# A fused FFN, attention, FFN kernel: the ramp's order, rounding squares and weight transposes are rearranged

### What does this kernel compute?

```python
def fp4_quant_dequant(x):            # blocks of 16
    scale = jnp.maximum(jnp.max(jnp.abs(xb), axis=-1, keepdims=True) / 6.0, 1e-12)
    idx = jnp.searchsorted(_MID, jnp.abs(xb / scale))
    return (_GRID[idx] * jnp.sign(xb / scale) * scale).reshape(shape)

def ffn(x):                          # w_gate, w_up: 352 x 128, w_down: 128 x 352
    h = jax.nn.silu(fp4_linear(x, w_gate)) * fp4_linear(x, w_up)
    return fp4_linear(h, w_down)     # fp4_linear quantises both operands, then x @ w.T

x = x + 0.5 * ffn(layernorm(x))
x = x + causal_attention(layernorm(x), W_q, W_k, W_v)
x = x + 0.5 * ffn(layernorm(x))
```

### What does the change do?

The weights' squares go to PSUM (`b_u` for gate and up, `b_d` for down) and no longer to SBUF. The ramp's row tiles 0, 1 and 2 take their squares from `b_x`, with both additions on VectorE. The gate and up weights are transposed into `b_s`, those of down into `b_d`. Gate waits for the first weight copy and up for the second, where gate waited for both. Seven 128 x 128 float32 products into `b_g` are put on TensorE after the first row quotient. The order of the stages in the ramp is another one, and the waits on the weight copies move with it.

```diff
@@ -37,6 +37,7 @@
     WC = F // WR
     PAIRS = 2
     AHEAD = 5
+    AWAKE = 7
     assert D == P and T == 4 and WR * WC == F and T * NB + 1 == 33 and 2 * FB == 44
 
     x_v = x.rearrange("b (t p) d -> p (b t) d", p=P)
@@ -72,7 +73,6 @@
         w_down_scale = sb("w_down_scale", [P, 3, WC * NB])
         w_inv = sb("w_inv", [P, 3, WC * NB])
         w_v4 = sb("w_v4", [P, 3, 512])
-        w_sq = sb("w_sq", [P, 3, 512], BF16)
         w_sum = sb("w_sum", [P, 3, 512])
         w_q4 = sb("w_q4", [P, 3, 512])
         wguT = sb("wguT", [P, 2, F])
@@ -198,6 +198,9 @@
         s_att = sem("attention_done")
         s_out = sem("stored")
 
+        def w_sq(m):
+            return b_u[:, m, :] if m < 2 else b_d
+
         class LayerNorm:
 
 
@@ -261,44 +264,45 @@
             first_rows(0, "scales")
             weights("square", 0)
             weights("quantise", 1)
+            first_rows(0, "rounding")
+            weights("quotient", 1)
+            weights("keep awake")
+            first_rows(0, "grid")
+            weights("square", 1)
             weights("round", 0)
-            weights("quotient", 1)
-            first_rows(0, "rounding")
             weights("rescale", 0)
-            weights("square", 1)
-            first_rows(0, "grid")
+            first_rows(0, "transpose")
             weights("turn", 0)
-            first_rows(1, "normalise")
             weights("copy", 0)
             weights("round", 1)
-            first_rows(0, "transpose")
-            weights("quantise", 2)
+            first_rows(1, "normalise")
             weights("rescale", 1)
-            weights("quotient", 2)
             weights("turn", 1)
             weights("copy", 1)
+            first(0, 0, False, (0,))
             first_rows(1, "scales")
+            weights("quantise", 2)
+            first_rows(1, "rounding")
+            weights("quotient", 2)
+            first(0, 0, False, (1,))
+            first_rows(1, "grid")
+            weights("square", 2)
+            first(0, 0, False, (2,))
             first_rows(2, "statistics")
-            weights("square", 2)
             weights("round", 2)
-            first_rows(1, "rounding")
+            weights("rescale", 2)
+            weights("turn", 2)
             first_rows(2, "normalise")
-            first_rows(1, "grid")
-            first(0, 0, False, (0,))
-            weights("rescale", 2)
+            weights("copy", 2)
+            weights("qk")
             first_rows(2, "scales")
-            first(0, 0, False, (1,))
-            weights("turn", 2)
-            weights("copy", 2)
-            first(0, 0, False, (2,))
-            first_rows(3, "statistics")
-            weights("qk")
-            first_rows(2, "rounding")
             weights("qk product")
             first(1, 1, False, (0,))
-            first_rows(3, "normalise")
+            first_rows(2, "rounding")
+            first_rows(3, "statistics")
             first(1, 1, False, (1,))
             first_rows(2, "grid")
+            first_rows(3, "normalise")
             first(1, 1, False, (2,))
             loop(eng, first, 2, B - 3, 2)
 
@@ -542,12 +546,11 @@
                 def part(m, stage):
                     if base > 0:
                         return
-                    if stage == "statistics":
+                    if stage == "normalise":
                         inv_std(ffn_norm, m, m == 0)
                     elif stage == "scales":
+                        pool.wait_ge(s_xsum, m)
                         x_quotient(m, m % 2)
-                    elif stage == "rounding":
-                        x_add_magic(m)
                     elif stage == "grid":
                         if m >= 2:
                             pool.wait_ge(s_xT, m - 1)
@@ -571,17 +574,17 @@
             def w_square(m):
                 act.wait_ge(s_wv, m + 1)
                 n = F if m == 2 else WC * D
-                s.activation(w_sq[:, m, 0:n], w_v4[:, m, 0:n], ACT.Square, scale=ROUND_SQUARE ** 0.5).then_inc(s_wsq, 1)
+                s.activation(w_sq(m)[:, 0:n], w_v4[:, m, 0:n], ACT.Square, scale=ROUND_SQUARE ** 0.5).then_inc(s_wsq, 1)
 
             def w_copy(m):
                 act.wait_ge(s_wT, m + 1)
                 if m < 2:
-                    s.activation(wguT[:, m, :], b_g[:, m, 0:F], ACT.Copy).then_inc(s_wcopy, 1)
+                    s.activation(wguT[:, m, :], b_s[:, m, 0:F], ACT.Copy).then_inc(s_wcopy, 1)
                 else:
 
-                    s.activation(wdT[:, 0:FC - 1, :], b_s[:, 0, 0:(FC - 1) * P].rearrange("p (c n) -> p c n", n=P),
+                    s.activation(wdT[:, 0:FC - 1, :], b_d[:, 0:(FC - 1) * P].rearrange("p (c n) -> p c n", n=P),
                                  ACT.Copy, scale=0.5).then_inc(s_wcopy, 1)
-                    s.activation(wdT[0:FLAST, FC - 1, :], b_s[0:FLAST, 0, (FC - 1) * P:FC * P],
+                    s.activation(wdT[0:FLAST, FC - 1, :], b_d[0:FLAST, (FC - 1) * P:FC * P],
                                  ACT.Copy, scale=0.5).then_inc(s_wcopy, 1)
 
             def x_normalise(n, b, par, some=range(T)):
@@ -636,7 +639,7 @@
             def h_square(n, j, bank):
                 act.wait_ge(s_hv, n + 1)
                 if bank == "weights":
-                    act.wait_ge(s_wcopy, 4)
+                    act.wait_ge(s_wcopy, 2)
                 elif bank == "scores":
                     act.wait_ge(s_exp, 4 * B)
                 else:
@@ -682,7 +685,7 @@
                                 x_square(base + x1[0])
                     if 1 in parts:
                         if x1 and not start:
-                            x_round_number(base + x1[0], 4 + x1[0])
+                            x_round_number(base + x1[0], x1[0] + 1)
                         if pair(2 * k - 3):
                             h_copy(2 * g - 3, False)
                         if pair(2 * k - 1):
@@ -765,7 +768,7 @@
                     if i == 0 and ahead(k - 4):
                         x_scales(B + b - 4)
                         x_square(B + b - 4)
-                        x_round_number(B + b - 4, 3 + b - 3)
+                        x_round_number(B + b - 4, b - 3)
                     if i == 1 and ahead(k - 2):
                         act.wait_ge(s_xv, B + b - 3)
                         x_normalise(B + b - 2, b - 2, k % 2, (0, 1))
@@ -784,8 +787,7 @@
                         x_normalise(m, m, m % 2)
                     elif stage == "rounding":
                         x_scales(m)
-                        x_square(m)
-                        x_round_number(m, m + 1)
+                        x_square_in_bank(m)
                 return part
 
             run_layers(act, ffn(0), rows(0), att_step, ffn(B), rows(B), weights)
@@ -821,11 +823,11 @@
             def w_round(m):
                 n = F if m == 2 else WC * D
                 dve.wait_ge(s_wsq, m + 1)
-                v.scalar_tensor_tensor(w_sum[:, m, 0:n], w_sq[:, m, 0:n], ROUND_BASE, w_v4[:, m, 0:n],
+                v.scalar_tensor_tensor(w_sum[:, m, 0:n], w_sq(m)[:, 0:n], ROUND_BASE, w_v4[:, m, 0:n],
                                        ALU.add, ALU.add).then_inc(s_wround, 1)
                 dve.wait_ge(s_wround, 2 * m + 1)
 
-                v.scalar_tensor_tensor(w_v4[:, m, 0:n], w_sq[:, m, 0:n], ROUND_BASE, w_sum[:, m, 0:n],
+                v.scalar_tensor_tensor(w_v4[:, m, 0:n], w_sq(m)[:, 0:n], ROUND_BASE, w_sum[:, m, 0:n],
                                        ALU.add, ALU.subtract).then_inc(s_wround, 1)
 
             def moments(norm, n, b, start):
@@ -1064,7 +1066,9 @@
                         x_down(m)
                         x_inverse(m)
                     elif stage == "grid":
-                        x_take_magic(m)
+                        x_add_square(m)
+                        dve.wait_ge(s_xsum, m + 1)
+                        x_take_square(m)
                 return part
 
             run_layers(dve, ffn(0), rows(0), att_step, ffn(B), rows(B), weights)
@@ -1079,18 +1083,24 @@
                 pe.wait_ge(s_wq4, m + 1)
                 if m < 2:
                     for c in range(WC):
-                        last = t_.transpose(b_g[:, m, c * WR:(c + 1) * WR], w_q4[0:WR, m, c * D:(c + 1) * D],
+                        last = t_.transpose(b_s[:, m, c * WR:(c + 1) * WR], w_q4[0:WR, m, c * D:(c + 1) * D],
                                             ident[0:WR, 0:WR])
                 else:
                     for c in range(FC):
                         r = P if c < FC - 1 else FLAST
-                        last = t_.transpose(b_s[0:r, 0, c * P:(c + 1) * P], w_q4[:, m, c * P:c * P + r], ident[:, :])
+                        last = t_.transpose(b_d[0:r, c * P:(c + 1) * P], w_q4[:, m, c * P:c * P + r], ident[:, :])
                 last.then_inc(s_wT, 1)
 
             def weights(piece, m=0):
                 if piece == "turn":
                     w_transpose(m)
+                elif piece == "keep awake":
+
+                    pe.wait_ge(s_xv, 1)
```

(11 more changed lines are left out.)

### Where does the old version spend its time?

One profiled execution on the slowest core, in us unless ns is written; L12 is line 12 of the kernel. 1 busy time (PEld: TensorE's weight loads), 2 busy tenths in 40 slices (PEclk: granted clock), 3 DMA queues, 4 the chain that ended last, 5 costly groups with the idle time before them and its releaser, 6 DMA issues.

```text
span 280.8 us, 5202 instructions
## 1 busy us (share of the span) xinstructions
PE 239.2 (85%) x1423; PEld 180.2 (64%) x1423; DVE 222.4 (79%) x561; ACT 183.7 (65%) x416; POOL 210.9 (75%) x281
## 2 busy tenths in 40 slices
PE   0038789999999999999999999969699899899984
PEld 0024467777877769877777766855378568668673
DVE  3986999999999967427777897558999898988770
ACT  2546776776777555765568987775567757755651
POOL 5778797977979997445657799436788898896591
PEclk9999999999999999999999999999799999999998
DMA  5800000000000000000000000000000110011012
GB/s 160 244 0 1 1 1 2 0 1 0 0 0 2 0 1 2 0 0 4 1 2 1 4 0 0 2 1 1 0 2 4 35 37 24 18 37 34 6 37 75
DMA packets 7390, 5.21 MB, mean 19 GB/s; under 512 B 262, under 2 KB 6598, under 8 KB 7366
## 3 DMA queue, kind: packets, MB, share of 16 engines
q1 hardware_dynamic: 7366, 4.93, 6.2%
HBM read 2.83 MB, written 2.10 MB: 18 GB/s over the span
## 4 chain that ended last, share of the span: by engine, by line
PE 30%; POOL 24%; DVE 18%; issue 18%; ACT 5%; POOLq 1%; DVEq 0%; ACTq 0%
PE b_d L1171 6%; POOL hq L481 5%; PE b_s L1209 4%; PE b_g L1131 4%; PE b_u L1139 3%; DVE hid L867 3%; POOL h_v L470 3%; PE b_g L1235 3%; POOL resid L489 3%; POOL x_sum L458 2%; POOL xq L463 2%; DVE h_ngrid L918 2%; DVE ffn_norm_stats L836 2%; POOL late_xq L463 2%; POOL x_v L450 2%
## 5 line engine op out<-in xcount | busy, mean ns | idle before, releaser
L1131 PE MATMUL b_g<-wguT,xqT 128*128 128x352 f32 x128 | 46.2, 483 | 8.4 <-ACT hqT L652 4.5
L470 POOL TENSOR_TENSOR h_v<-hid,h_inv 128x704 f32<-128x704 f32 x32 | 44.4, 1388 | 11.2 <-DVE h_inv L889 10.9
L1171 PE MATMUL b_d<-wdT,hqT 128*128 128x128 f32 (+1 forms) x384 | 51.8, 277 | 0.8 <-ACT hqT L652 0.7
L481 POOL TENSOR_TENSOR hq<-h_ngrid,h_nscale 128x352 f32<-128x352 f32 x64 | 49.4, 794 | 1.7 <-DVE h_ngrid L918 1.5
L1171 PEld LDWEIGHTS b_d<-wdT,hqT 128*128 128x128 f32 (+1 forms) x384 | 47.2, 191 | 3.9 <-ACT hqT L652 1.0
L1139 PE MATMUL b_u<-wguT,xqT 128*128 128x352 f32 x128 | 46.1, 484 | 0.8 <-DVE hid L867 0.7
L652 ACT ACTIVATE hqT<-b_g 128x384 f32<-128x384 f32 x64 | 28.1, 487 | 13.7 <-PE b_g L1152 13.6
L1131 PEld LDWEIGHTS b_g<-wguT,xqT 128*128 128x128 f32 x128 | 22.3, 193 | 21.2 <-ACT hqT L652 7.3
L867 DVE TENSOR_TENSOR hid<-sg,b_u 128x704 f32<-128x704 f32 x32 | 27.7, 865 | 8.8 <-PE b_u L1139 7.6
L1139 PEld LDWEIGHTS b_u<-wguT,xqT 128*128 128x128 f32 x128 | 24.0, 198 | 14.5 <-DVE hid L867 3.3
L590 ACT ACTIVATE xn<-resid,ffn_norm_nmean_rstd,ffn_norm_rstd 128x128 f32<-128x128 f32 (+1 forms) x64 | 26.8, 484 | 8.3 <-POOL ffn_norm_nmean_rstd L436 8.3
(11 more groups left out here) (109 smaller groups left out, 467.7 us busy)
## 6 DMA issues: line engine op xcount, KB each, us to landing
out<-resid SPq DMA_DIRECT2D x8, 256.0 KB, 2.3
resid<-L_attn_x SPq DMA_DIRECT2D x2, 256.0 KB, 3.9
w_gate_raw<-L_ffn_w_gate SPq DMA_DIRECT2D x1, 176.0 KB
w_up_raw<-L_ffn_w_up SPq DMA_DIRECT2D x1, 176.0 KB
w_down_raw<-L_ffn_w_down SPq DMA_DIRECT2D x1, 176.0 KB, 5.1
qkv_raw<-L_attn_W_q SPq DMA_DIRECT2D x1, 64.0 KB, 8.1
qkv_raw<-L_attn_W_k SPq DMA_DIRECT2D x1, 64.0 KB, 3.7
qkv_raw<-L_attn_W_v SPq DMA_DIRECT2D x1, 64.0 KB, 3.8
```

Source lines behind the costliest of these rows:

```text
L470: g.tensor_tensor(h_v4[:, j, :].rearrange("p (n k) -> p n k", k=BLOCK), hid[:, j, :, :].rearrange("p t (n k) -> p (t n) k", k=BLOCK), h_in ...
L481: g.tensor_tensor(hq[:, j, t, 0:F].rearrange("p (n k) -> p n k", k=BLOCK), h_ngrid[:, j, t * F:(t + 1) * F].rearrange("p (n k) -> p n k", ...
L1131: last = t_.matmul(b_g[:, t, 0:F], xqT[:, par, c * P:(c + 1) * P], wguT[:, 0, :], start=True, stop=True)
L1171: last = t_.matmul(at, hqT[0:r, t, c * P:(c + 1) * P], wdT[0:r, c, :], start=not start and c == 0, stop=(c == FC - 1))
```

### How fast was the old version?

| what | value |
| --- | --- |
| median of 3 runs | 283.27 us |
| profiled execution, its time | 282.6 us |
| its span in the trace | 280.8 us |
| TensorE matmul busy | 239.2 us (85%) |
| VectorE busy | 222.4 us (79%) |
| GpSimd busy | 210.9 us (75%) |
| ScalarE busy | 183.7 us (65%) |

### What happened to the run time?

The kernel now needs 2.3% more time.

The changed kernel takes 289.74 us (median of 4 runs, 288.51 to 290.00) beside 283.29 us before: a ratio of 1.0228, 95% interval 1.0210 to 1.0245. It is 6.45 us slower.

What follows compares the result with a forecast made beforehand. The prediction took VectorE, busy 13.40 of 14.00 us behind the ramp, to pass on nearly whole what it loses there: of a 2 to 3.5 us delay it took 2.2, so 283.3 + 2.2 = 285.5 us, range 282.0 to 288.0.

Steps and rivals of the forecast that it cites:

- the loss sits in VectorE's idle time and its work stays even: In the ramp: VectorE saves some 2.5 us of work against 2.1 us added, but idles for late row tiles.
- squares in PSUM make the rounding passes short: In the ramp: slow VectorE passes beside GpSimd, such as 1.42 us over 512 columns, fall to about 0.65 us.
- the first hidden product comes near 22 us: In the ramp: first hidden product starts near 22 us instead of 28.1; woken TensorE does gate and up in 1.45 us.
- VectorE idles about 4.0 us for tile 2 and about 3 us for tile 1: In the ramp: VectorE idles about 4.0 us near 28 to 32 us, about 3 us near 16 to 19 us.
- the second hidden product starts near 33.4 us: In the ramp: queued behind tile 2's scales, the second hidden product starts near 33.4 us, not 31.60.
- by the fourth hidden product the delay is 2 to 3.5 us, of which 2.2 us reach the end: Late in the ramp: 2 to 3.5 us delay, tile 3's statistics coming late; 2.2 us taken for the end.
- TensorE stays slow at gate and up, loss about 4 us: In the ramp: alternative case where TensorE stays slow at gate and up, losing about 4 us; no separate chance given.

Runs made afterwards that it cites:

- the kernel with tile 2's normalise moved: Changed kernel with tile 2's normalise right behind its statistics, ahead of the third weight's round and rescale: 287.08 us, ratio 1.0123 against the kernel before.

### Why the direction was right and the size too small

The prediction was that the kernel would take 285.5 us, 2.2 us more than before, since VectorE would stand idle for rows whose normalising comes too late. It took 289.74 us, 6.45 us more.

The main cause of the 6.45 us is the new order of the ramp's stages: it puts the normalising of the later row tiles behind the weights, and VectorE, which has no slack behind the ramp, stands idle for it. With the order of the kernel before and every other part of the change kept, the kernel took 282.44 us instead of 289.74, 0.34% (0.19% to 0.49%) under the kernel before. With tile 2's statistics and normalise put early again it took 285.68 us (4.1 us back), and with tile 3's as well 284.51 us (another 1.2 us). So by the medians 5.3 us of the order's 7.3 us are these two tiles; in the profiles, from the end of the first row tile's quotient on GpSimd to the fifth hidden product (VectorE's product of gate and up, one for each half sequence), these two tiles are 3.9 of 6.1 us. The last 2.1 us, between 284.51 and 282.44 us, was not taken apart by a run. With tiles 2 and 3 early VectorE's waits add up to 6.1 us (3.1 for tile 1's normalise, 2.1 for a late and slow up of tile 1, 0.9 for the square of the down weights), with the old order to 4.7 us.

Point by point:

- **That the loss sits in VectorE's idle time and its work stays even**: right. The forecast was 2.5 us less work against 2.1 us more; between the first row quotient and the fifth hidden product VectorE was busy 30.54 us before and 30.47 us after, while the stretch grew from 35.29 to 41.57 us.
- **That squares in PSUM make the rounding passes short**: right. A pass over 512 columns took 0.69 us while GpSimd was at work, against 1.42 us with squares in SBUF. By the Trainium skill's page "GPSIMD Engine Reference", section "1. Specifications", VectorE and GpSimd share their SBUF interfaces and get in each other's way where a VectorE instruction has two SBUF inputs; the trace agrees, as the 1.42 us pass had two inputs in SBUF and the 0.69 us pass one of them in PSUM. Which of the two engines is slowed differs from pass to pass, as the last section shows.
- **That the first hidden product comes near 22 us**: 1.3 us too early. It came at 23.32 instead of 28.10 us. The seven 128 x 128 products did speed TensorE up, but it fell back during a pause: the first gate took 2.40 us and the first up 2.07, where the forecast had 1.45 us each. That lateness reached the second hidden product whole. With the seven products left out the kernel took 290.30 us, which the runs don't tell from 289.74; in the profiles the first hidden product then came 1.0 us later, counted from the quotient, and the second 1.0 us later too.
- **That VectorE idles about 4.0 us for tile 2 and about 3 us for tile 1**: right, measured 4.26 and 3.15 us.
- **That the second hidden product starts near 33.4 us**: 34.66 us. The forecast put 11.4 us between the first and the second, and it was 11.34 us; the error is the first one's 1.3 us.
- **That by the fourth hidden product the delay is 2 to 3.5 us, of which 2.2 us reach the end**: this is the step that failed; the mechanism was right and this term mis-sized. The delay was 4.80 us at the fourth, 5.90 us at the fifth, and 5.91 us at the last one. The 5.90 us add up as follows:
  - 1.8 us at the second hidden product, as forecast (33.4 against 31.60 us).
  - 1.26 us more there, since the first one came late at the slow rate. The prediction kept the slow clock as a case of its own and left it out of this sum.
  - 1.09 us up to the third. VectorE's idle time is TensorE's too: the granted clock fell to 0.50, and gate and up of tile 1 took 2.55 and 2.18 us. With TensorE kept busy through the pause the two took 1.35 us each and 0.54 us of the 1.09 went; the kernel took 288.41 us, 1.3 us less. The other 0.55 us is argued from the trace: tile 3's statistics (1.2 us of VectorE) stand here, which before were done ahead of the second.
  - 0.65 us up to the fourth, also argued from the trace: rounding tile 1 is two passes of 0.69 us on VectorE there, before one of 0.81 us.
  - 1.10 us up to the fifth. VectorE waits 1.00 us for tile 3's normalise, and with tile 3's statistics and normalise moved forward 1.07 us of it went; the kernel took 1.2 us less. The prediction named tile 3's statistics but stopped its walk at the fourth hidden product, one short of where tile 3 binds.

  Besides, the prediction took a low value of its own 2 to 3.5 us for the end, as if some of it would be made good, though it had noted itself that VectorE was busy 13.40 of 14.00 us there: the 5.90 us of the fifth hidden product were 5.91 us at the last.
- **The case "TensorE stays slow at gate and up, loss about 4 us"** was the nearest of the cases but still 2.4 us short. Its condition was largely met, as the first gate and up took 2.40 and 2.07 us; the terms behind the second hidden product were missing in it as well.

### What carries over to other kernels?

When in-order engines share one list of stages, moving a stage forward moves all the others back: for each engine, ask which short stage now stands behind a long chain of the other engines, and walk the list until every moved stage has been waited for, not just to the first loss. Where the bottleneck engine has no slack behind the ramp, count its idle time: here the first result came 4.8 us sooner, but the new order put 11.3 us between it and the second, where it had been 3.5 us. And look at what TensorE does behind a new pause: here gate and up ran at the lower clock, 2.0 us longer together, of which 0.5 us showed in VectorE's next start.

Starts of single executions also need a common origin: the first row quotient began between 10.25 and 11.81 us in the eight profiles, which is more than some of the effects looked for.

### What did the runs show of the hardware?

- The clock column of the kernel before reads 1.00 from 21 to 27 us, while its eight gate and up records took 2.68 and 2.55 us for four. In the kernel after, records of that length, such as 2.55 us for four at 35.64 us, stand in windows that read 0.50. So 1.00 near the start of these traces does not show that TensorE ran at full speed; the length of equal records does.
- Seven 128 x 128 products took 3.33 us (14 records of 0.24 us, against 0.12 us each for the records of the extra products at 27.7 us in the kernel with TensorE kept busy: 2.84 us for 24). The row transposes right behind them were still slow (1.12 us for four, against 0.66 us for the next such group), the weights' transposes behind those fast: four of 88 rows took 0.53 us against 0.82 us before. After a pause from 16.5 to 18.6 us the granted clock read 0.50 from 20 us, in the middle of a busy gate. So the gain of waking TensorE lasted for two groups of transposes. It did not come every time: in the profile of the kernel with tile 2's normalise moved, the same seven products were followed by transposes at 0.85 us and a first gate of 2.62 us, no faster than without any products (0.85 and 2.62 us). The Trainium skill's page "TensorE: Matmul & The Clock Gate", section "What's actually happening", says that the array passes between two clock states by how busy it has lately been; the trace agrees, with granted clocks of 0.50 and 1.00 in windows that lie wholly in one state.
- With 29 idle products placed in the pause the granted clock stayed at 1.00 and gate and up took 1.35 us each, though VectorE's work was the same (30.36 against 30.47 us): here the extra products held the clock, and 1.3 us by the medians was all that came of it.
- Where a VectorE pass with two inputs in SBUF met a GpSimd instruction, the one that began second took longer. From the kernel before:

```profile
16.80 0.68 DVE L824 SCALAR_TENSOR_TENSOR w_sum<-w_sq,w_v 128x512 f32<-128x512 bf16 x1
16.96 1.44 POOL L463 TENSOR_TENSOR xq<-x_ngrid,x_nscale 128x512 f32<-128x512 f32 x1 [0.62 <-DVE x_ngrid L894]
17.51 1.43 DVE L828 SCALAR_TENSOR_TENSOR w_v<-w_sq,w_sum 128x512 f32<-128x512 bf16 x1
```

  The first pass began ahead of GpSimd's instruction and took 0.68 us, and GpSimd's took 1.44 us, where it takes 1.06 us in the changed kernel; the second began behind it and took 1.43 us. The pairs at 12.11 and 12.27 us (0.63 and 1.37 us) and at 12.27 and 12.77 us (1.37 and 1.42 us) show the same.
